# Sums of weight blocks made in PSUM with plus and minus the identity, and a last pair stored without an accumulating transfer

## What was changed

The sums of W's quarters are no longer made on VectorE. TensorE turns a quarter into PSUM by a matmul with the identity (`pe.matmul` with f32 operands in place of `pe.transpose`), and subtracts another operand there by matmuls of that operand's high and low part with minus the identity (`take_off`). ScalarE and VectorE split each of the 14 pieces straight from PSUM. The second quarter of W is loaded ahead of x. GpSimd makes the sums of x of pair 0 and six of its seven low parts. In the last window the rows of x are loaded into the free block buffer and added by VectorE ahead of the end; the last product is made in two halves of the columns, and each half of the last tile is stored from the SyncE queue when VectorE has added it. The steady window keeps its instructions. The diff, cut:

```diff
-        W_banks = [0, 4, 0, 4]
+        AT = {
+            (A11_B11, 0): 0, (A11_B11, 1): 1, (S1_T1, 0): 2, (S1_T1, 1): 3, (S4_B22, 0): 4, (S4_B22, 1): 5,
+            (A12_B21, 0): 6, (S2_T2, 0): 7, (A12_B21, 1): 8, (S2_T2, 1): 9,
+            (S3_T3, 0): 10, (A22_T4, 0): 11, (S3_T3, 1): 12, (A22_T4, 1): 13,
+        }
+        W_BANK = {A11_B11: 0, S4_B22: 0, S2_T2: 0, S3_T3: 0, S1_T1: 4, A12_B21: 4, A22_T4: 4}
...
+        def x_sums():
+            A11, A12 = x_turned[:, 0, 0:UH], x_turned[:, 0, UH:U]
+            A21, A22 = x_turned[:, 1, 0:UH], x_turned[:, 1, UH:U]
+            return [(x_sum[:, 0], A21, A22, ALU.add), (A21, A11, A21, ALU.subtract),
+                    (x_sum[:, 1], x_sum[:, 0], A11, ALU.subtract), (x_sum[:, 2], A12, x_sum[:, 1], ALU.subtract)]
+        def W_piece(i, h):
+            bank = W_BANK[i] + 2 * h
+            return acc[:, bank:bank + 2]
...
             load_W(B11)
+            load_W(B12)
             load_x_blocks(0)
-            load_W(B12)
             sp.dma_start(slots[:, :], slots_dram).then_inc(slots_loaded, 16)
             load_W(B22)
             load_W(B21)
...
             load_x_blocks(1)
             load_A(1, slots_of(1))
             windows(sp, window)
+            for n in range(2):
+                sp.wait_ge(x_turned_done, LAST * 2 + n + 1)
+                sp.dma_start(x_rows[:, n], tile_of(x_tiles, LAST, n)).then_inc(x_rows_loaded[n], 16)
+            for h in range(2):
+                sp.wait_ge(end_done, h + 1)
+                sp.dma_start(quadrants(tile_of(out_tiles, LAST, 1), h), quadrants(out_sb[:, 1], h)
+                             ).then_inc(end_stored, 16)
+            sp.wait_ge(end_stored, 32)
...
+            pool.wait_ge(constants_set, CONSTANTS)
+            pool.wait_ge(x_turned_done, 2)
+            for i, (to, a, b, op) in enumerate(x_sums()):
+                if i > 0:
+                    pool.wait_ge(x_sum_done, i)
+                pool.tensor_tensor(to, a, b, op).then_inc(x_sum_done, 1)
+            pool.wait_ge(x_sum_done, 4)
+            for i in (A11_B11, S1_T1, A12_B21, A22_T4, S2_T2, S4_B22):
+                if i > 0:
+                    pool.wait_ge(x_lo_done, i)
+                pool.wait_ge(x_hi_done, i + 1)
+                pool.tensor_tensor(x_lo[:, i], x_source(i), x_hi[:, i].bitcast(F32), ALU.subtract
+                                   ).then_inc(x_lo_done, 1)
+            for p in range(LAST):
                 for n in range(2):
                     add_x_and_store(p, n)
-            for n in range(2):
-                pool.wait_ge(stored[n], PAIRS * 16)
+            pool.wait_ge(out_done, LAST * 4 + 2)
+            pool.dma_start(tile_of(out_tiles, LAST, 0), out_sb[:, 0]).then_inc(stored[0], 16)
+            pool.wait_ge(stored[0], PAIRS * 16)
+            pool.wait_ge(stored[1], LAST * 16)
...
+            def W_high(i, h):
+                act.wait_ge(W_set, AT[i, h] + 1)
+                nc.scalar.activation(right_hi(i, slice(2 * h, 2 * h + 2)), W_piece(i, h), ACT.Copy
+                                     ).then_inc(W_hi_done, 1)
             for n in range(2):
                 act.dma_start(B_raw[P - Q + n:P - Q + n + 1, 0, :], bias_dram).then_inc(bias_loaded, 16)
-            W_copy(B11, S1_T1)
-            W_high(B11, A11_B11)
-            W_copy(B12, S3_T3)
+            act.wait_ge(constants_set, CONSTANTS)
+            nc.scalar.activation(minus_ident[:, :], ident[:, :], ACT.Copy, scale=-1.0).then_inc(minus_done, 1)
+            W_high(A11_B11, 0)
+            W_high(A11_B11, 1)
             act.wait_ge(bias_loaded, 32)
-            act.wait_ge(constants_set, CONSTANTS)
             nc.scalar.activation(B_split[BIAS, 0], B_raw[BIAS, 0], ACT.Copy).then_inc(bias_done, 1)
+            W_high(S1_T1, 0)
+            W_high(S1_T1, 1)
             for i in (A11_B11, S1_T1, A12_B21, A22_T4):
                 x_high(i, 0)
-            W_high(B22, S4_B22)
-            T_high(0, S1_T1)
-            W_high(B21, A12_B21)
+            W_high(S4_B22, 0)
+            W_high(S4_B22, 1)
+            W_high(A12_B21, 0)
+            W_high(S2_T2, 0)
+            W_high(A12_B21, 1)
+            W_high(S2_T2, 1)
             A_high(0)
-            T_high(2, S2_T2)
-            T_high(3, A22_T4)
             x_high(S2_T2, 0)
             x_high(S4_B22, 0)
-            T_high(1, S3_T3)
+            W_high(S3_T3, 0)
+            W_high(A22_T4, 0)
+            W_high(S3_T3, 1)
+            W_high(A22_T4, 1)
             windows(act, window)
-            u3_out(PAIRS - 1, (PAIRS - 1) % 2)
...
+            def add_rows(at, n, g, copy):
+                dve.wait_ge(copied, LAST * COPIES + copy + 1)
+                dve.wait_ge(x_rows_loaded[n], 16)
+                nc.vector.tensor_tensor(held[:, at], held[:, at], x_rows[:, n, OH * g:OH * (g + 1)], ALU.add
+                                        ).then_inc(x_rows_added, 1)
+            def last_window(b):
+                sum_21(LAST - 1, 1 - b)
+                x_low(S3_T3, LAST)
+                sum_22(LAST - 1, 1 - b)
+                B_low(LAST)
+                add_rows(HELD_OF[P1_OUT], 0, 0, P1_OUT)
+                add_rows(HELD_OF[P5_OUT], 1, 1, P5_OUT)
+                h_split(LAST)
+                dve.wait_ge(x_rows_added, 1)
+                sum_11(LAST, b)
+                dve.wait_ge(lora_done, LAST * 4 + L21 + 1)
+                dve.wait_ge(stored[1], LAST * 16)
+                nc.vector.tensor_tensor(
+                    out_sb[:, 1, 0:OH].rearrange("p (h o) -> p h o", h=2), slot(V)[:, :, 0:OQ],
+                    x_rows[:, 1, 0:OH].rearrange("p (h o) -> p h o", h=2), ALU.add).then_inc(part_done, 1)
+                add_rows(HELD_OF[U2_OUT], 0, 1, U2_OUT)
+                dve.wait_ge(x_rows_added, 3)
+                sum_12(LAST, b)
+                dve.wait_ge(lora_done, LAST * 4 + L22 + 1)
+                nc.vector.tensor_tensor(
+                    out_sb[:, 1, OH:O].rearrange("p (h o) -> p h o", h=2), slot(Y_OF[b])[:, :, 0:OQ],
+                    held[:, HELD_OF[P5_OUT]].rearrange("p (h o) -> p h o", h=2), ALU.add).then_inc(part_done, 1)
+                dve.wait_ge(part_done, 2)
+                for h in range(2):
+                    dve.wait_ge(half_done, h + 1)
+                    where = quadrants(out_sb[:, 1], h)
+                    both = acc[:, 2 * X_OF[b] + h:2 * X_OF[b] + h + 1, 0:OQ].to_broadcast([P, 2, OQ])
+                    nc.vector.tensor_tensor(where, where, both, ALU.add).then_inc(end_done, 1)
...
-            def T_sum(n, i, left, right, hi_at=None):
-                for h in range(2):
-                    if hi_at is not None:
-                        dve.wait_ge(W_hi_done, hi_at + h + 1)
-                    kt = slice(2 * h, 2 * h + 2)
-                    nc.vector.tensor_tensor(T_full[:, i, kt], left(h), right(h), ALU.subtract).then_inc(T_done, 1)
...
+            def W_low(i, h):
+                dve.wait_ge(W_hi_done, AT[i, h] + 1)
+                kt = slice(2 * h, 2 * h + 2)
+                nc.vector.tensor_tensor(W_lo[:, i, kt], W_piece(i, h), right_hi(i, kt).bitcast(F32), ALU.subtract
+                                        ).then_inc(W_lo_done, 1)
+            W_low(A11_B11, 0)
+            W_low(A11_B11, 1)
+            W_low(S1_T1, 0)
+            W_low(S1_T1, 1)
             turn_x(0)
-            sum_x(0)
-            W_low(B11, A11_B11, 0)
-            dve.wait_ge(W_turned, 4)
-            dve.wait_ge(W_copied, 4)
-            T_sum(0, S1_T1, quarter(B12), full(S1_T1))
             dve.wait_ge(bias_done, 1)
-            dve.wait_ge(constants_set, CONSTANTS)
             nc.vector.scalar_tensor_tensor(B_split[BIAS, 1], B_split[BIAS, 0].bitcast(F32), bias_part[BIAS, 0:1],
                                            B_raw[BIAS, 0], ALU.mult, ALU.add).then_inc(bias_done, 1)
             dve.wait_ge(bias_done, 2)
             nc.vector.tensor_scalar(B_split[BIAS, 0], B_split[BIAS, 1].bitcast(F32), 1.0, None, ALU.mult
                                     ).then_inc(bias_done, 1)
-            dve.wait_ge(W_copied, 4)
-            T_sum(1, S3_T3, quarter(B22), full(S3_T3), 2)
-            dve.wait_ge(T_done, 2)
-            T_sum(2, S2_T2, quarter(B22), full(S1_T1), 2)
-            W_low(B22, S4_B22, 2)
-            x_low(A11_B11, 0)
-            T_low(S1_T1, 4)
-            x_low(S1_T1, 0)
-            dve.wait_ge(T_done, 6)
-            T_sum(3, A22_T4, quarter(B21), full(S2_T2), 6)
-            W_low(B21, A12_B21, 6)
-            x_low(A12_B21, 0)
-            x_low(A22_T4, 0)
+            W_low(S4_B22, 0)
+            W_low(S4_B22, 1)
+            W_low(A12_B21, 0)
+            W_low(S2_T2, 0)
+            W_low(A12_B21, 1)
             A_difference(0)
+            W_low(S2_T2, 1)
             A_low(0)
-            T_low(A22_T4, 10)
-            T_low(S2_T2, 8)
-            x_low(S2_T2, 0)
-            x_low(S4_B22, 0)
-            T_low(S3_T3, 12)
+            W_low(S3_T3, 0)
+            W_low(A22_T4, 0)
 ```

(196 more changed lines are left out.)

## The program it belongs to

```python
# x (128, 64, 1024); W (1024, 1024); b (1024); lora_As (32, 1024, 16); lora_Bs (32, 16, 1024), all f32
A = lora_As[adapter_mapping]
Bm = lora_Bs[adapter_mapping]
lora_h = jnp.einsum('bti,bir->btr', x, A)
lora_out = jnp.einsum('btr,bro->bto', lora_h, Bm)
out = x + jnp.einsum('bti,oi->bto', x, W) + b + 2.0 * lora_out
```

## Where the time went without the edit

| what | value |
|---|---|
| time, median of 3 runs | 759.92 us (758.73 to 760.19) |
| the profiled execution | 759.02 us, span 757.2 us |
| TensorE busy | 709.7 us (94%) |
| VectorE / ScalarE / GpSimd busy | 78% / 50% / 13% |
| granted TensorE clock, 32.00 to 39.60 us and 39.60 to 43.00 us | 0.50 and 0.50 |
| granted TensorE clock, 43.00 to 57.00 us | 0.99 |
| granted TensorE clock, 62.00 to 66.00 us | 0.50 |
| TensorE busy, 741.00 to 757.20 us | 0.51 us of 16.20 |

### Profiler output for the unedited kernel

How to read it: one execution, slowest core, us unless ns; L and a number is a source line. 1 busy time by engine, 2 the same in 40 slices (tenths; PEclk the granted TensorE clock), 3 DMA queues, 4 the chain that set the end, 5 groups by cost and what they waited for, 6 DMA issues and landing times.

```text
span 757.2 us, 18510 instructions
## 1 busy us (share of the span) xinstructions
PE 709.7 (94%) x5696; PEld 708.8 (94%) x5696; DVE 590.7 (78%) x984; ACT 376.2 (50%) x628; POOL 95.7 (13%) x141
## 2 busy tenths in 40 slices
PE   4198999999999999999999999999999999999991
PEld 4197999999999999999999999999999999999991
DVE  4987788778777887787778877877788778778840
ACT  4464455555444555554445555544455555444530
POOL 1001011111111111111111111110111111101111
PEclk8688999999999999999999999999999999999996
DMA  9324778978778898778778997877788976787544
GB/s 285 76 42 100 158 177 188 184 146 170 169 156 171 176 190 178 151 164 171 157 170 176 187 186 143 170 170 154 171 176 184 179 160 156 171 163 168 126 112 111
DMA packets 227416, 121.91 MB, mean 161 GB/s; under 512 B 206915, under 2 KB 206916, under 8 KB 227398
## 3 DMA queue, kind: packets, MB, share of 16 engines
q0 software_dynamic: 18432, 67.12, 38.3%
q1 hardware_dynamic: 208962, 54.56, 37.2%
q10 hardware_dynamic: 4, 0.01, 0.0%
HBM read 88.09 MB, written 33.55 MB: 161 GB/s over the span
## 4 chain that ended last, share of the span: by engine, by line
PE 90%; DVE 5%; DMA 2%; SPq 1%; issue 1%; ACT 1%; POOL 0%; DVEq 0%
PE acc L625 29%; PE acc L632 28%; PE acc L629 27%; PE acc L661 4%; DMA out_sb<-in_x 1%; DVE W_lo L555 1%; DVE T_full L563 1%; SPq L214 1%; DMA T_full<-in_L_cond_W 1%; DVE W_lo L547 1%; DVE x_lo L443 1%; PE acc L708 0%; DVE B_split L464 0%; ACT TB_hi L392 0%; DVE B_split L579 0%
## 5 line engine op out<-in xcount | busy, mean ns | idle before, releaser
L629 PE MATMUL acc<-W_lo,x_hi 128*128 128x256 f32 x1792 | 359.7, 283 | 0.0
L629 PEld LDWEIGHTS acc<-W_lo,x_hi 128*128 128x128 f32 x1792 | 298.1, 196 | 0.0
L625 PE MATMUL acc<-TA_hi,x_hi 128*128 128x256 f32 (+1 forms) x1024 | 220.5, 296 | 17.5 <-DVE TA_hi L457 17.5
L632 PE MATMUL acc<-TA_hi,x_lo 128*128 128x256 f32 (+1 forms) x1024 | 213.6, 289 | 0.0
L625 PEld LDWEIGHTS acc<-TA_hi,x_hi 128*128 128x128 f32 x1024 | 168.2, 196 | 17.7 <-issue 17.7
L336 ACT COPY held<-acc 128x512 f32<-128x512 f32 x128 | 75.1, 587 | 206.8 <-PE acc L632 206.8
L632 PEld LDWEIGHTS acc<-TA_hi,x_lo 128*128 128x128 f32 x1024 | 161.4, 196 | 0.0
L494 DVE TENSOR_TENSOR out_sb<-acc,held 128x512 f32<-128x512 f32 x128 | 88.1, 689 | 88.7 <-PE acc L661 43.9
L625 PE MATMUL acc<-TB_hi,x_hi 128*128 128x256 f32 x768 | 155.3, 284 | 0.0
L632 PE MATMUL acc<-TB_hi,x_lo 128*128 128x256 f32 x768 | 155.3, 284 | 0.0
L329 ACT ACTIVATE B_split<-B_raw 32x2048 fp32r<-32x2048 f32 x64 | 122.6, 1915 | 0.8
(11 more groups left out here) (46 smaller groups left out, 389.3 us busy)
## 6 DMA issues: line engine op xcount, KB each, us to landing
x_blk<-in_x SPq DMA_DIRECT2D x256, 128.0 KB, 5.9
out_sb<-in_x POOLq DMA_DIRECT2D x64, 512.0 KB, 6.0
out<-out_sb POOLq DMA_DIRECT2D x64, 512.0 KB, 3.6
A_raw<-in_L_cond_lora_As SPq DMA_DIRECT2D x128, 64.0 KB, 4.0
B_raw<-in_L_cond_lora_Bs SPq DMA_DIRECT2D x128, 64.0 KB, 2.1
T_full<-in_L_cond_W SPq DMA_DIRECT2D x2, 1024.0 KB, 5.5
out_sb<-in_L_cond_W SPq DMA_DIRECT2D x1, 1024.0 KB, 7.4
held<-in_L_cond_W SPq DMA_DIRECT2D x1, 1024.0 KB, 9.8
```

What stands on the lines that cost most here:

```text
L625: pe.matmul(acc[:, 2 * at + n, 0:OQ + n * h_columns], left(x_hi, i, kt), columns(i, kt, n, h_columns), start=first and kt == 0, stop=False ...
L629: pe.matmul(acc[:, 2 * at + n, 0:OQ], left(x_hi, i, kt), W_lo[:, i, kt, OQ * n:OQ * (n + 1)], start=False, stop=False, skip_group_check=no ...
L632: last = pe.matmul(acc[:, 2 * at + n, 0:OQ + n * h_columns // 2], left(x_lo, i, kt), columns(i, kt, n, h_columns // 2), start=False, stop= ...
```

## Measured

Change in run time: -2.6%.

The kernel after takes 739.40 us (median of 4 runs, 739.24 to 739.62) against 759.89 us; the ratio is 0.9737 (95% interval 0.9725 to 0.9749). The profiled execution's span fell from 757.2 to 737.7 us, by 19.5.

| mark | before, us | after, us | gained so far |
|---|---|---|---|
| LoRA products of the first window begin | 61.72 | 56.97 | 4.75 |
| LoRA products of the second window begin | 85.86 | 78.62 | 7.24 |
| last matmul of the last product ends | 740.66 | 733.66 | 7.0 |
| span ends | 757.2 | 737.7 | 19.5 |

What follows compares the result with a forecast made beforehand. TensorE was taken to bound the loop over pairs (94% busy), unchanged, so gains come at the two ends: 759.9 - 9.5 (end) - 5.5 (start) = 745 us, between 738 and 753.

Steps and rivals of the forecast that it cites:

- The end: Behind the last matmul: without the serial accumulating transfers the span ends at 748 instead of 757.2 us, 9.5 us gained.
- The terms named: Behind the last matmul: VectorE sum about 0.7 us, issue about 0.65, half-size store with 3 to land and 3 to close.
- The closing of 3: At the kernel's end: 3 us from the last store's landing to the close of the span.
- The halves: At the kernel's end: only one VectorE sum of about 0.7 us and a half-size store stand behind the last matmul.
- The first product: At the start: begins at 37 to 40 us against 39.62, little gained, since the splitting of 14 pieces stays serial.
- VectorE's backlog: At the start: VectorE then has no backlog, so TensorE's 3.8 us wait for hT goes.
- The half clock: At the start: most of the half clock after the hT wait and at the first product goes; together about 5.5 us.
- The rival: four times a transpose: At the start: 64 f32 turnings add 26 to 41 us of TensorE work, perhaps 20 absorbed; 763 us, slower 0.05.

## Afterwards

### Why the prediction was right, and where its terms missed

The forecast was 745 us, faster, between 738 and 753; the time is 739.4. The main cause of the 20.5 us is the end: x reaches the last tiles by ordinary loads, made ahead, and VectorE sums, so no accumulating transfer stands behind the last product. With the old end put back alone the kernel took 752.2 us (the kernel before 759.4 beside it), so the end is worth 12.8 us and the start 7.2. Both were forecast with the right mechanism in the main, and too small.

- **The end, 9.5 us forecast, 12.8 measured.** The terms named add up to 748.05, which is 9.2 us and not 9.5. The serial transfers were read rightly: the accumulating transfer of the pair's first 128-row tile, 5.08 us, held GpSimd's queue, in which the second, 5.80 us, had to wait. Leaving them out, with the last tile stored whole by GpSimd, gave 8.8 us (752.2 to 743.4). The term that was mis-sized is what stands behind the last sum: 0.65 us to issue, 3 to land and 3 to close, 6.65 in all. In after 3.3 us stand there: 2.1 pass from the last sum (734.38) to the last byte (736.5) and 1.2 more to the end. The closing of 3 was carried over from a span whose last store was GpSimd's. The last tile's store, issued from SyncE's queue in place of GpSimd's, took the kernel from 743.4 to 739.8 us, with the last bytes at nearly the same moment, 737.7 us, in both traces.
- **The halves.** The forecast put half a sum and a half-size store behind the last product. With both halves summed there and the whole tile in one store the kernel took 739.8 us against 739.4: 0.4 us, with ranges that overlap. A 256 KB store took 2.5 us from issue to landing, a 512 KB one 2.6.
- **The first product, forecast at 37 to 40 us, began at 40.39**, just outside, 0.8 us later than before. That little is gained there was right: TensorE still waited 6.3 us for split pieces of W ahead of it, and 0.8 more at it.
- **VectorE's backlog.** The forecast had the 3.8 us wait for hT (the operand of the small LoRA products, made by VectorE) go, as VectorE has no backlog then. It went, and the backlog is the reason: with eight VectorE subtractions of the size of W's sums put right ahead of hT's work the wait was 8.0 us and the kernel took 749.3. But the forecast named two reliefs, the sums of W and the x work given to GpSimd, and the second was not needed: with all of pair 0's x work back on VectorE the kernel took 739.3 us, the same. Whether it would have done alone, with the sums of W left on VectorE, is open.
- **The half clock.** The forecast's 5.5 us for the start held 3.8 of waiting and only 1.7 for the half clock after it and at the first product. With the wait in the kernel before filled by matmuls the granted clock stayed at 1.00 (2.4 GHz) where it had been 0.50 (1.2 GHz), and the next 24.14 us took 21.75: 2.4 us in that trace, while the times of the two kernels differ by 2.0. The first products gave 1.7 more: from the first product's start to the wait's 18.3 us passed before (39.62 to 57.94), while 16.6 passed in after up to the same place (40.39 to 56.97). Before, the clock was 0.50 from 39.60 to 43.00 us, behind 17.5 us in which TensorE stood; in after it was 1.00 from 40.00 to 44.00. So 3.8 + 2.4 + 1.7 - 0.8 = 7.1, where the traces show 7.2 by the second window and 7.0 by the last product.
- **The rival: four times a transpose.** The forecast feared 26 to 41 us more TensorE work if a turning by f32 matmul cost four transposes. It took 0.255 us against 0.133 for a transpose (2.13 us for 16), both at a granted clock of 1.00: 1.9 times and not four. All 64 took 19.2 us against 12.3, so 6.9 more, and the waits of the start took them in: the first product began only 0.8 us later. The Trainium skill, FP8 and Floating Point Precision (TensorE Precision Notes), counts four passes for true FP32; the trace shows two records for each turning and not its passes, and the measured time decides here.

### What to carry to other kernels

Look at what stands behind the last matmul as a chain of its own: an accumulating transfer that runs beside TensorE's work in the loop has nothing to hide behind at the end (5.1 and 5.8 us, one after the other), and the queue of the last store counts, too (3.6 us here). In the start, look for the engine whose backlog reaches the first wait of TensorE, and price that wait with the slow clock that follows it (2.4 us more behind 3.8 us of waiting, but 1.4 behind 8.0: in these two cases the longer wait cost less clock). Work moved to an idle engine is a gain only if the engine it left was ending something: of two reliefs of VectorE, the sums of W (9.3 us) and the x work of pair 0 (6.8 us), the second brought nothing once the first was made.

### What the runs showed of the hardware

- A span whose last store was issued by GpSimd ended 3.7 us after the last byte had moved, one whose last store was SyncE's 0.8 us after it, with the same 512 KB. Other spans bear this out: 3.8 us in the kernel before and with the old end put back (GpSimd's store last), 1.2 in after (SyncE's). What passes in that time no trace here shows; the engine that waits for the landing changed with the queue. The first byte, too, came later from GpSimd: about 1.1 us after the start of the issue (735.34 to 736.4) against 0.8 (735.45 to 736.3). The Trainium skill, DMA: Bandwidth & Descriptors (Specifications), gives about 1 and 0.6 us for the first byte of the two paths. These traces agree on the first and on the order; for SyncE the 0.8 us measured here decide.
- While GpSimd made the first two sums of x, VectorE's small bias operation took longer; the timeline of after has it beside the first:

```profile
23.05 2.28 POOL L347 TENSOR_TENSOR x_sum<-x_turned 128x512 f32<-128x512 f32 x1 [18.33 <-DVE x_turned L471]
...
24.25 1.64 DVE L638 TENSOR_SCALAR B_split<-B_split 2x1024 fp32r<-2x1024 f32 x1
```

  With the sums on VectorE the bias operation took 0.69 us, as before; GpSimd's second sum took 1.60 us, its third and fourth 1.27, and VectorE's of the same size 0.69. One of the two low parts of A (128x256) took VectorE 1.52 us beside GpSimd's later work and 0.42 without it. So VectorE was slowed while GpSimd worked; that GpSimd was slowed by VectorE, too, fits its times, but no run isolates it. It did not show in the kernel's time (739.4 against 739.3 us).
